# Cross-attention: VectorE takes one of three low-part subtractions of each group

**Trace summary.** How to read it: one execution, slowest core, us unless ns; L and a number is a source line. 1 busy time by engine, 2 the same in 40 slices (tenths; PEclk the granted TensorE clock), 3 DMA queues, 4 the chain that set the end, 5 groups by cost and what they waited for, 6 DMA issues and landing times.

```text
span 613.0 us, 10558 instructions
## 1 busy us (share of the span) xinstructions
PE 550.8 (90%) x3380; PEld 497.8 (81%) x3380; DVE 441.2 (72%) x477; ACT 362.5 (59%) x643; POOL 412.5 (67%) x204
## 2 busy tenths in 40 slices
PE   8788799989999897989999997979999999989785
PEld 7676688879988787978988887969888888978775
DVE  2746587858887886869886885867977878858703
ACT  2333577665675575665674675555775567565722
POOL 4100667687695867587695967477886967699773
PEclk9967799989999999999998998998999999989997
DMA  6144848587668765687678766487567786686751
GB/s 188 35 103 91 212 126 177 122 193 172 177 130 202 176 171 140 128 202 179 172 133 195 189 153 152 98 210 184 150 148 155 182 204 160 123 196 147 186 119 33
DMA packets 111327, 95.19 MB, mean 155 GB/s; under 512 B 69526, under 2 KB 90162, under 8 KB 111282
## 3 DMA queue, kind: packets, MB, share of 16 engines
q1 hardware_dynamic: 89038, 73.62, 51.0%
q10 hardware_dynamic: 22244, 20.94, 14.1%
HBM read 15.40 MB, written 0.46 MB: 26 GB/s over the span
## 4 chain that ended last, share of the span: by engine, by line
POOL 46%; issue 26%; PE 13%; DVE 5%; SPq 4%; DMA 2%; ACT 2%; POOLq 1%; ACTq 0%; DVEq 0%
POOL wt_lo L369 40%; SPq L282 4%; POOL ctx_hi L360 3%; POOL ctx_lo L363 3%; DVE turned L755 2%; DVE neg_max L737 2%; DMA wt_lo<-turned 2%; PE scores L437 2%; PE scores L439 2%; PE scores L438 2%; PE pv L525 1%; PE pv L527 1%; PE pv L526 1%; ACT wt_hi L686 1%; PE misc L450 1%
## 5 line engine op out<-in xcount | busy, mean ns | idle before, releaser
L369 POOL TENSOR_TENSOR wt_lo<-wt_lo,wt_hi 128x1024 fp32r<-128x1024 f32 (+2 forms) x144 | 354.3, 2488 | 176.7 <-ACT wt_hi L686 176.5
L737 DVE TENSOR_REDUCE neg_max<-scores 128x1 f32<-128x1446 f32 x104 | 172.9, 1663 | 94.1 <-PE scores L439 93.4
L755 DVE STREAM_TRANSPOSE turned<-weights 128x1536 f32<-128x1536 f32 (+1 forms) x104 | 184.0, 1770 | 31.8 <-ACT weights L638 19.9
L525 PE MATMUL pv<-wt_hi,ctx_hi 128*128 128x256 f32 (+2 forms) x552 | 170.9, 310 | 26.9 <-POOL wt_lo L369 23.6
L686 ACT ACTIVATE wt_hi<-wt_lo 128x1024 fp32r<-128x1024 f32 (+2 forms) x144 | 146.6, 1085 | 52.3 <-DMA wt_lo<-turned 26.2
L527 PE MATMUL pv<-wt_lo,ctx_hi 128*128 128x256 f32 (+2 forms) x552 | 161.8, 293 | 0.0
L526 PE MATMUL pv<-wt_hi,ctx_lo 128*128 128x256 f32 (+2 forms) x552 | 161.5, 293 | 0.0
L636 ACT ACTIVATE weights<-scores,neg_max 128x964 f32<-128x964 f32 x104 | 110.1, 1059 | 53.6 <-DVE neg_max L737 53.6
L525 PEld LDWEIGHTS pv<-wt_hi,ctx_hi 128*128 128x128 f32 x552 | 105.3, 191 | 41.9 <-POOL wt_lo L369 27.6
L437 PE MATMUL scores<-ctxT_hi,q_hi 128*128 128x482 f32 x312 | 124.3, 398 | 6.5 <-ACT weights L638 6.4
L438 PE MATMUL scores<-ctxT_lo,q_hi 128*128 128x482 f32 x312 | 122.6, 393 | 0.0
(11 more groups left out here) (92 smaller groups left out, 380.7 us busy)
## 6 DMA issues: line engine op xcount, KB each, us to landing
wt_lo<-turned SPq DMA_DIRECT2D x432, 96.0 KB, 3.0
wt_lo<-turned SPq DMA_DIRECT2D x96, 144.0 KB, 3.1
wt_lo<-turned ACTq DMA_DIRECT2D x144, 96.0 KB, 3.4
recip_rows<-recip_line SPq DMA_DIRECT2D x40, 128.0 KB, 3.3
ctx_in<-in_ctx_dram SPq DMA_DIRECT2D x7, 704.0 KB
wt_lo<-turned ACTq DMA_DIRECT2D x32, 144.0 KB, 4.3
wt_lo<-turned SPq DMA_DIRECT2D x48, 48.0 KB, 2.6
recip_rows<-recip_line SPq DMA_DIRECT2D x8, 192.0 KB, 4.4
```

The costliest lines, as they stand in the source:

```text
L369: pool.tensor_tensor(low, low.bitcast(F32), piece_of(wt_hi[g % 2], g, piece).bitcast(F32), ALU.subtract).then_inc(wt_lo_done, 1)
L525: pe.matmul(o, ctx_hi[:, c, :], hi, start=(c == 0), stop=False)
L737: dve.tensor_reduce(neg_max[:, t:t + 1], src[:, :, 0:CW], AX.XY, ALU.max, negate=True)\
L755: dve.transpose(target, source).then_inc(squares_turned, 1)
```

**Starting point.**

| what | value |
|---|---|
| time, median of 3 runs | 610.46 us (604.7 to 614.43) |
| profiled execution | 614.81 us, span 613.0 us |
| PE busy | 550.8 us (90%) |
| PEld busy | 497.8 us (81%) |
| DVE busy | 441.2 us (72%) |
| ACT busy | 362.5 us (59%) |
| POOL busy | 412.5 us (67%) |
| chain that ended last | POOL 46%, of it `wt_lo` L369 40%; issue 26%; PE 13% |
| mean granted clock of TensorE | 0.957 of full speed |

**Computes.**

```python
B, Lq, _ = q.shape                              # 8, 100, 128
qh = (q @ W_qs).reshape(B, Lq, N_HEAD, K_DIM)   # 16 heads of 64
kh = (k @ W_ks).reshape(B, k.shape[1], N_HEAD, K_DIM)
vh = (v @ W_vs).reshape(B, v.shape[1], N_HEAD, V_DIM)
attn = jnp.einsum('bqhd,bkhd->bhqk', qh, kh) / temperature
attn = jax.nn.softmax(attn, axis=-1)
out = jnp.einsum('bhqk,bkhd->bqhd', attn, vh).reshape(B, Lq, N_HEAD * V_DIM)
out = out @ fc_w + fc_b
x = out + residual
...
return (x - mu) * jax.lax.rsqrt(var + LN_EPS) * ln_g + ln_b
```

**Patch.** The low part of the middle piece (`LOW_BY_DVE = 1`) of every group is computed by VectorE in a new function `middle_low`, with its own semaphore. It is issued in the step after the one in which ScalarE makes the high parts, behind that step's `attend` and ahead of its `maximum`. GpSimd's `low_half` returns at once for that piece. In the tail three calls stand ahead of the `attend` calls.

```diff
--- before.py
+++ after.py
@@ -32,6 +32,7 @@
 PRODUCTS = {0: (3, 0, 6), 1: (3, 6, 12), 2: (4, 0, 6), 3: (4, 6, 12), 4: (5, 0, 6), 5: (5, 6, 12),
             6: (0, 0, 4), 7: (0, 4, 8), 8: (0, 8, 12), 9: (1, 0, 6), 10: (1, 6, 12), 11: (2, 0, 6), 12: (2, 6, 12)}
 SPLITS = {1: 4, 3: 5, 5: 0, 8: 1, 10: 2, 12: 3}
+LOW_BY_DVE = 1
 ATTENDS = {0: 2, 2: 3, 4: 4, 6: 5, 9: 0, 11: 1}
 PROJ_STEP = 6
 SIDE = {2: ("q", 0), 5: ("q", 1), PROJ_STEP: ("proj", 0), 8: ("ctxT", 0), 9: ("ctxT", 1), 10: ("ctxT", 2),
@@ -184,6 +185,7 @@
         scores_ready, max_ready, exp_done = sem("scores_ready"), sem("max_ready"), sem("exp_done")
         squares_turned = sem("squares_turned")
         moved = [sem(f"moved{i}") for i in range(3)]
+        middle_lo_done = sem("middle_lo_done")
         wt_hi_done, wt_lo_done, pv_done = sem("wt_hi_done"), sem("wt_lo_done"), sem("pv_done")
         total_ready, recip_ready, recip_stored = sem("total_ready"), sem("recip_ready"), sem("recip_stored")
         rows_spread = [sem(f"rows_spread{i}") for i in range(2)]
@@ -218,6 +220,10 @@
 
         def n_piece(b, g, piece):
             return b * (PIECES * NG) + (PIECES * g + piece + 1)
+
+        def n_low(b, g, piece):
+
+            return b * ((PIECES - 1) * NG) + ((PIECES - 1) * g + piece + 1 - (piece > LOW_BY_DVE))
 
         def n_group(b, g):
             return b * NG + (g + 1)
@@ -364,6 +370,8 @@
                                    ALU.subtract).then_inc(ctx_lo_done, 1)
 
             def low_half(b, g, piece):
+                if piece == LOW_BY_DVE:
+                    return
                 pool.wait_ge(wt_hi_done, n_piece(b, g, piece))
                 low = piece_of(wt_lo[g % 3], g, piece)
                 pool.tensor_tensor(low, low.bitcast(F32), piece_of(wt_hi[g % 2], g, piece).bitcast(F32),
@@ -533,7 +541,10 @@
                     if c % PIECE == 0:
                         if g == 0:
                             pe.wait_ge(ctx_lo_done, b * PIECES + (c // PIECE + 1))
-                        pe.wait_ge(wt_lo_done, n_piece(b, g, c // PIECE))
+                        if c // PIECE == LOW_BY_DVE:
+                            pe.wait_ge(middle_lo_done, n_group(b, g))
+                        else:
+                            pe.wait_ge(wt_lo_done, n_low(b, g, c // PIECE))
                     product(g, c, dst)
 
             pe.wait_ge(zeros_set, 1)
@@ -773,6 +784,12 @@
                 dve.tensor_tensor(ctxT_lo[:, par, part], src[:, 0:w], ctxT_hi[:, par, part].bitcast(F32),
                                   ALU.subtract).then_inc(ctxT_lo_done, 1)
 
+            def middle_low(b, g):
+                dve.wait_ge(wt_hi_done, n_piece(b, g, LOW_BY_DVE))
+                low = piece_of(wt_lo[g % 3], g, LOW_BY_DVE)
+                dve.tensor_tensor(low, low.bitcast(F32), piece_of(wt_hi[g % 2], g, LOW_BY_DVE).bitcast(F32),
+                                  ALU.subtract).then_inc(middle_lo_done, 1)
+
             def attend(b, g, src):
 
                 dve.wait_ge(rows_spread[g % 2], n_spread(b, g))
@@ -836,6 +853,12 @@
                         g = ATTENDS[t]
                         if not (first and before(t, g)):
                             attend(b - 1 if before(t, g) else b, g, pv)
+                    if t - 1 in SPLITS:
+                        g = SPLITS[t - 1]
+                        if not (first and before(t - 1, g)):
+                            middle_low(b - 1 if before(t - 1, g) else b, g)
+                    elif t == 0 and not first:
+                        middle_low(b - 1, SPLITS[TILES - 1])
                     if t < TILES - 1:
                         maximum(score_set(par, t + 1), b, t + 1)
                     elif not last:
@@ -867,8 +890,11 @@
                     dve.scalar_tensor_tensor(z[:, b, :], z[:, b, :], rstd[:, b:b + 1], rows_in[:, 2, :],
                                              ALU.mult, ALU.add).then_inc(result_ready, 1)
 
+            middle_low(B - 1, 3)
             attend(B - 1, 2, pv)
+            middle_low(B - 1, 4)
             attend(B - 1, 3, pv)
+            middle_low(B - 1, 5)
             attend(B - 1, 4, banks[0])
             finish(0, B - 1, 1)
             attend(B - 1, 5, banks[1])
```

**Effect.** The edit cost 3.9% of the run time.

| | before | after |
|---|---|---|
| time, median | 609.57 us (604.7 to 614.43, 4 runs) | 631.22 us (630.03 to 633.38, 4 runs) |
| ratio to before | | 1.0387, 95% interval 1.0315 to 1.0458 |
| profiled execution, its span | 614.81 us, 613.0 us | 633.38 us, 631.6 us |
| DVE busy | 441.2 us | 550.3 us |
| POOL busy | 412.5 us | 328.6 us |

The change made the kernel 3.9% slower, outside the range that was given. The ratio compares fast runs alone, and of the four runs before, the one of 614.43 us counts as slow, so that the two medians give a little less. In the two profiled executions the loss lies in the steady batches: from the first split of `ctx_in` in the second batch to that in the last (six batches), 125.4 to 541.7 us became 122.1 to 561.2 us, 22.8 us more; what comes behind the last one takes 71.3 us before and 70.4 us after.

What follows compares the result with a forecast made beforehand. TensorE, busy 90% of the span, was taken to bound the steady part. 610.5 - 19 (middle-piece waits) + 11 (lateness) - 2 (last two groups) = 600.5 us, rounded up to 602, range 592 to 618.

Steps and rivals of the forecast that it cites:

- the 19 us of gain: TensorE's waits for low parts: two thirds of 28.4 us taken to be for middle pieces and saved, 19 us.
- 11 us for the lateness: New TensorE waits, charged because held middle pieces on VectorE make the maximum, exponential and next high part later: 11 us.
- The mechanism: On VectorE, an operation with both operands in SBUF waits for GpSimd's running one; many middle pieces wait 0.3 to 2 us.
- half of the lateness stays hidden: On ScalarE, about half of the lateness stays hidden, since it mostly waits for TensorE's side work before its high parts.
- The 2 us of gain at the end: The last two groups, whose low parts are exposed, gain about 1 us each: 2 us off the sum.
- The rival that was named: 48 middle pieces each wait 2.40 us; 173 us fills VectorE's idle 172 us; near 626 us. Over 2% slower: chance 0.15.
- 1.2 us for a subtraction of 1024: On VectorE, one middle-piece subtraction of 1024 costs about 1.2 us, twice the 0.67 us of a 512-wide one.
- VectorE has room for that work: About 57 us added to VectorE's 441 us busy, mostly into its idle time before the row maximum.

**Why the prediction was wrong.**

The forecast was 602 us: 610.5, less 19 us for TensorE's waits for middle pieces, plus 11 us for VectorE coming late, less 2 us at the end. The kernel took 631.22 us, 3.9% slower.

**The main cause: VectorE's subtraction is held by GpSimd's running subtraction, at a place ahead of the row maximum.** With both operands in SBUF it ended only after the GpSimd operation that was under way; at one place it took 3.30 us for 1.2 us of work. The 48 operations held VectorE for 126.5 us; their work is 60.2 us by an operation of the same sizes with one operand in SBUF. Behind each stand the row maximum, the exponential, the moves, the next high part and GpSimd's next first piece, all in order: ScalarE's wait for the maximum went from 53.6 to 121.1 us and TensorE's waits for low parts from 28.4 to 39.2 us, of which those for GpSimd's first piece of group 5 went from 10.3 to 20.8 us. With that single-operand operation in its place, and the middle low part left out, the kernel took 603.48 us; with VectorE held there for 123 us by operations that stop no other engine, again without the middle low part, 625.09 us, 2.9% slower. With the same subtraction done on the last piece, at the end of the step where GpSimd is mostly idle, it took 609.63 us, ratio 1.0014.

**The step that failed first: the 19 us of gain.** It took two thirds of TensorE's idle time that ended with a low part, 28.4 us, to be for middle pieces and to be time that could be saved. The share was too large: by their places in the trace before, 24 of the 37 waits but only 11.2 of the 28.4 us stand at the head of a middle piece, and the first pieces have 15.5 us. And it was worth nothing that could be measured: with the middle piece left out on both engines the ratio was 1.0006 (0.9963 to 1.0049), and with every low part left out 0.9863, 9 us of 28.4. TensorE waits for whatever comes last; when that comes sooner, the next thing is last: with the middle piece left out, the waits for the rescaled products at the projection grew from 6.8 to 10.4 us and those for the context load from 1.6 to 5.3 us.

**The second step that failed: 11 us for the lateness.** The mechanism was named before the result, from one VectorE operation that took 3.66 us and ended with GpSimd's. Its size was half of what was measured: with no gain beside it, the loss of 3.9% is about 23.6 us. The prediction held that half of the lateness stays hidden, because ScalarE mostly waits for TensorE's side work ahead of its high parts. At the place that was read in the changed kernel it did not: a maximum for which ScalarE waited 2.99 us delayed an exponential, and ScalarE's moves and high parts behind that exponential started late as well. The 2 us of gain at the end came out at 0.9 us in the profiled executions. The rival that was named, VectorE filled up and 626 us, was near in time (the 626 us does not follow from its sum, which only just fills the span), but its reason does not hold: VectorE was busy 503 us both in a kernel of 632.1 us (three groups, ahead of the maximum) and in one of 609.63 us (all six, at the end of the step). So how full VectorE was does not decide it; where the operation stands in VectorE's order, and what it meets there, does.

**What was right:** 1.2 us for a subtraction of 1024 that is not held (at the end of the step, 28 of 32 took 1.18 to 1.23 us), and that VectorE has room for that work.

**What stays open:** where the loss beyond the 17.6 us (2.9%) of holding VectorE comes from; GpSimd being stopped by VectorE is the candidate that was not separated. Nor does the time follow from the length of the holds alone: when GpSimd's operations were cut in halves, VectorE's 48 subtractions took 40 us less, but TensorE waited 45.7 us for GpSimd and the kernel took 635.39 us. No version here beats the kernel before by a change of who subtracts; the ceiling, with all low parts left out, is 1.4%.

**What to carry to other kernels.**

Work moved from GpSimd to VectorE is only moved if the two don't meet: a VectorE operation with two SBUF operands costs its own time plus what is left of GpSimd's operation, and all that stands behind it in VectorE's order pays. So put it where GpSimd is idle and nothing urgent follows, which here cost nothing but gained nothing either, or give it one operand from PSUM or one operand at all, and look at what is next in the engine's order rather than at the engine's busy share. Before pricing a gain by a list of waits, leave the waited-for work out once: here 28.4 us of waits were worth some 9 us, and the third that was to be moved was worth nothing.

**What the runs showed of the hardware.**

Between two GpSimd operations issued back to back VectorE gets its turn: GpSimd's `ctx_hi`, 1.04 us by itself, took 2.56 us when VectorE's 1536-wide subtraction had come in ahead of it. These are GpSimd's and VectorE's lines at that place in the changed kernel's timeline:

```profile
347.81 3.47 POOL L377 TENSOR_TENSOR wt_lo<-wt_lo,wt_hi 128x1536 fp32r<-128x1536 f32 x1
...
348.10 4.79 DVE L790 TENSOR_TENSOR wt_lo<-wt_lo,wt_hi 128x1536 fp32r<-128x1536 f32 x1
...
351.23 2.56 POOL L366 TENSOR_TENSOR ctx_hi<-ctx_in,one 128x512 fp32r<-128x512 f32 x1
```

VectorE's operation was put off until 351.28 and ended at 352.89, 1.61 us later; GpSimd's next one stood still for 1.5 us meanwhile. A maximum over one SBUF operand of 1024 took 1.20 to 1.22 us in every one of its 32 executions with GpSimd at work beside it. A subtraction of 512 with one operand in PSUM (`ctxT_lo`) took 0.65 to 0.69 us in all 14 executions in the loop of the kernel before, with GpSimd at work through each.
